# Three look-up one-hots in phase B of a graph network kernel, all made by VectorE

## What was changed

All three look-up one-hots of three steps are made by VectorE, each in one comparison. ScalarE makes none, and its two constants, its tile `k_far` and the semaphore between its two activations go away. The comparison for step k + 2 stands at the start of step k on VectorE, ahead of the look-up of step k + 1.

```diff
         def turned(l, quad, i):
-            if i % 3 == 0:
-                return k_onehot[0], l * (QUADS + 1) + (quad + (i // 3 + 1))
-            return k_onehot[1], l * (2 * QUADS + 1) + (quad * 2 + (2 * (i // 3) + i % 3))
+
+            return k_onehot, l * (K_STEPS + 2) + (quad * 3 + (i + 1))
...
-                def look_onehot(b, i):
-
-
-                    c, k = i % 3, b * 6 + i
-                    sem, n = turned(l, b * 2, i)
-                    act.wait_ge(*columns_in(l, b, i))
-                    act.wait_ge(sem, n - 1)
-                    a.activation(k_far, k_cols[c], ACT.Abs, bias=minus_part[:, :]).then_inc(k_away, 1)
-                    if not isinstance(k, int):
-                        act.wait_ge(k_rows, l * (2 * (K_STEPS + 2)) + (k - 2) * 2)
-                    act.wait_ge(k_away, n)
-                    a.activation(look_t[c], k_far, ACT.Relu, bias=one[:, :], scale=-1.0).then_inc(sem, 1)
-
-                look_onehot(0, 1)
                 with act.Fori(0, B_BODIES) as b:
                     for i in range(6):
-                        if i % 3 != 1:
-                            look_onehot(b, i + 2)
-
                         act.wait_ge(k_xin[i % 3], (l * QUADS + (b * 2 + (i // 3 + 1))) * 16)
...
                 look_onehot(0, 0)
+                look_onehot(0, 1)
                 for c in range(PIECES):
...
                             build_onehot(g_hot, row_lo[:, ds(at_g, U)]).then_inc(g_w, 1)
-                            look_onehot(b, i + 2)
+                        look_onehot(b, i + 2)
                         look_up(i + 1, k + 1, next_at)
```

More of the change, by code:

```diff
@@ L143, in build @@
         eps = sb("eps", [PARTS, 1], F32)
-        one = sb("one", [PARTS, 1], F32)
-        minus_part = sb("minus_part", [PARTS, 1], F32)
         x_cur = sb("x_cur", [PARTS, NB, HID], F32)
@@ L233, in build @@
         k_cols = [in_p3([U, PARTS], BF16) for _ in range(3)]
-        k_far = in_p3([U, PARTS], BF16)
         picked = in_p3([U, NB], F32)
@@ L275, in build @@
         k_colin, k_xin, k_o = ([sem(f"{name}{c}") for c in range(3)] for name in ("k_colin", "k_xin", "k_o"))
-        k_away = sem("k_away")
-        k_onehot = [sem("k_onehot_dve"), sem("k_onehot_act")]
+        k_onehot = sem("k_onehot")
         k_rows, k_sel, k_wt, k_w, k_xs, g_xs, k_acc = (
@@ L734, in _ @@
             v.memset(eps[:, :], 1e-5)
-            v.memset(one[:, :], 1.0)
             v.memset(band[:, 0:PARTS - 1], 0.0)
@@ L743, in _ @@
             link(v.tensor_copy(part_f[:, :], part_i[:, :]))
-            v.tensor_scalar(minus_part[:, :], part_f[:, :], -1.0, None, ALU.mult)
             v.tensor_scalar(down, iota_f[:, :], -1.0, float(PARTS - 1), ALU.mult, ALU.add)
```

## The program it belongs to

```python
for l in range(N_LAYERS):                     # 3
    f1 = relu(x[row] @ nb_W[l] + nb_b[l])
    f2 = relu(x[col] @ self_W[l] + self_b[l])
    h = relu(concatenate([f1, f2], axis=1) @ att1_W[l] + att1_b[l])
    log_alpha = (h @ att2_W[l] + att2_b[l])[:, 0]
    mask = clip(sigmoid(log_alpha) * (ZETA - GAMMA) + GAMMA, 0.0, 1.0)
    rowsum = segment_sum(mask, row, num_segments=n) + 1e-06
    d_inv_sqrt = clip(rowsum ** (-0.5), 0.0, 10.0)
    vals = mask * d_inv_sqrt[row] * d_inv_sqrt[col]
    x = segment_sum(vals[:, None] * x[col], row, num_segments=n)
    out = out + x
x = layernorm(features + out)
```

## Baseline

| | before |
|---|---|
| time, median of 3 | 12388.22 us |
| time of the profiled execution | 12391.2 us |
| its span | 12389.4 us |
| PE, matmul, busy | 6557.2 us (53%) |
| DVE busy | 7282.2 us (59%) |
| ACT busy | 2931.4 us (24%) |
| POOL busy | 6159.0 us (50%) |
| chain that ended last | DVE 36%, PE 24%, another core or an unknown queue 21%, issue 15%, ACT 1% |

### Its profile

One profiled execution on the slowest core, in us unless ns is written; L12 is line 12 of the kernel. 1 busy time (PEld: TensorE's weight loads), 2 busy tenths in 40 slices (PEclk: granted clock), 3 DMA queues, 4 the chain that ended last, 5 costly groups with the idle time before them and its releaser, 6 DMA issues.

```text
span 12389.4 us, 207350 instructions
## 1 busy us (share of the span) xinstructions
PE 6557.2 (53%) x44721; PEld 5781.3 (47%) x44722; DVE 7282.2 (59%) x29682; ACT 2931.4 (24%) x7919; POOL 6159.0 (50%) x6324
## 2 busy tenths in 40 slices
PE   2154444444488874444444468885444444447886
PEld 1143343334477653443334356664334334336775
DVE  8855555555566655555555556665555555555656
ACT  0021111111155541111111135553111111115554
POOL 0056666666533336666666643334666666653332
PEclk6565555555577775555555567876555555557777
DMA  0022222222333332222222233332222222233322
GB/s 17 4 63 58 57 56 57 58 57 57 69 83 83 83 75 57 57 57 58 57 57 57 57 79 83 83 83 66 57 58 56 58 56 57 58 60 87 84 78 76
DMA packets 924898, 778.05 MB, mean 63 GB/s; under 512 B 697636, under 2 KB 700996, under 8 KB 924868
## 3 DMA queue, kind: packets, MB, share of 16 engines
q0 software_dynamic: 199680, 368.45, 13.4%
q1 hardware_dynamic: 725188, 409.31, 12.7%
HBM read 620.19 MB, written 157.08 MB: 63 GB/s over the span
## 4 chain that ended last, share of the span: by engine, by line
DVE 36%; PE 24%; another core or an unknown queue 21%; issue 15%; ACT 1%; DVEq 1%; POOL 0%; DMA 0%; ACTq 0%; SPq 0%; POOLq 0%
PE bank L464 12%; DVE onehots L903 11%; PE bank L569 6%; PE bank L574 3%; DVE hidden L922 3%; DVE hidden L920 3%; DVE small L925 2%; DVE mask L937 2%; DVE acc L803 2%; DVE acc L804 2%; DVE small L932 1%; DVE small L936 1%; PE bank L537 1%; DVE small L931 1%
## 5 line engine op out<-in xcount | busy, mean ns | idle before, releaser
L537 PE MATMUL bank<-p_all,onehot_t 128*128 x10032 | 2301.5, 424 | 3125.3 <-ACT onehot_t L648 2386.9
L537 PEld LDWEIGHTS bank<-p_all,onehot_t 128*128 128x128 f32 x10032 | 2186.7, 330 | 3341.0 <-issue 3341.0
L438 POOL DMA_INDIRECT got<-qx_table,index x2496 | 2379.0, 953 | 1475.0 <-issue 751.4
L451 POOL DMA_INDIRECT got<-y_table,index x1248 | 1269.6, 1017 | 2215.4 <-ACT index L707 1769.3
L648 ACT CAST onehot_t<-bank 128x1024 f32<-128x1024 bf16 x630 | 637.6, 1012 | 5445.2 <-remote 4580.1
L438 POOL DMA_INDIRECT g_hot<-qx_table,index x1248 | 1268.7, 1017 | 1109.1 <-ACT index L663 721.8
L973 DVE SCALAR_TENSOR_TENSOR p_all<-iota_b,col_hi,bank 128x104 f32<-128x104 bf16 x3768 | 960.1, 319 | 1157.9 <-remote 653.6
L903 DVE TENSOR_SCALAR onehots<-iota_b,rows_now 128x128 bf16<-128x128 bf16 x5040 | 921.2, 267 | 1072.5 <-remote 912.4
L438 POOL DMA_INDIRECT k_hot<-qx_table,index x1248 | 1190.6, 954 | 473.3 <-issue 373.6
L903 DVE TENSOR_SCALAR onehots<-iota_b,rows_b 128x128 bf16<-128x128 bf16 x5016 | 887.6, 270 | 748.1 <-remote 584.8
L464 PE MATMUL bank<-mask,onehots 128*128 128x3 bf16 x4992 | 574.2, 180 | 1412.3 <-issue 763.3
(11 more groups left out here) (163 smaller groups left out, 9644.9 us busy)
## 6 DMA issues: line engine op xcount, KB each, us to landing
p_all<-col_rows SPq DMA_DIRECT2D x474, 256.0 KB
kept_x<-got SPq DMA_DIRECT2D x312, 256.0 KB
k_x<-kept_x SPq DMA_DIRECT2D x312, 256.0 KB
got<-qx_table,index POOLq DMA_INDIRECT x2496
kept_x<-g_hot SPq DMA_DIRECT2D x156, 256.0 KB
p_all<-kept_x SPq DMA_DIRECT2D x156, 256.0 KB
g_hot<-qx_table,index POOLq DMA_INDIRECT x1248
k_hot<-qx_table,index POOLq DMA_INDIRECT x1248
```

Source lines behind the costliest of these rows:

```text
L438: pool.indirect_dma_start(got[j][:, k, :], None, qx_table, bass.IndirectOffsetOnAxis(ap=index[j][:, k:k + 1], axis=0)).then_inc(a_got[j], 16)
L451: pool.indirect_dma_start(got[j][:, k, 0:HID], None, y_table, bass.IndirectOffsetOnAxis(ap=index[j][:, k:k + 1], axis=0)).then_inc(g_got[j ...
L537: last = mm(bank_p[h][:, k, :], onehot_t[h][:, k, :], p_all[:, ds(ids[k], 1), :].rearrange("p o d -> p (o d)"), start=True, stop=True)
```

## Timing with the edit

Slower: a run takes 0.82% more time than it did.

The kernel after took 12488.74 us, the median of 8 runs (12469.75 to 12494.41), against 12385.87 us for the kernel before (12369.49 to 12402.21, 8 runs): a ratio of 1.0082, 95% interval 1.0071 to 1.0093. It is slower by 103 us, where 2 us were forecast. The profiled executions have spans of 12493.7 and 12389.4 us.

A forecast was written before the change was run, and what follows sets the result against it. The prediction took TensorE's work and "issue" time to bound phase B. It counted 5 us gained from ScalarE's removed activations against 7 us lost to VectorE's comparisons, net 2 us slower: 12390 us, 8 times in 10 between 12340 and 12440 us.

The forecast's parts named there:

- That TensorE holds most of the chain in phase B: In the 800 us read of phase B, TensorE's work and "issue" time set the pace, VectorE and ScalarE about 1% each or less.
- The prices: In the 800 us window, ScalarE loses 164.7 us of activations; VectorE gains 72 comparisons of 481 ns, 34.6 us.
- 5 us were counted for the removal of ScalarE's activations: TensorE's waits for ScalarE's rows in phase B: removing all would give 28 us; 5 us of gain was counted.
- they fall into that wait: VectorE's two new comparisons, at the start of a step, fall into its wait for TensorE ahead of the look-up (6.1 us).
- 7 us were counted for them: Added comparisons on VectorE: a fifth exposed, 0.2 us in each of 156 bodies, costs 30 us; 7 us of loss was counted.
- the reading of the "issue" gaps: Gaps of 0.4 to 1.0 us between TensorE's matmuls hold it, so it reaches ScalarE's earlier scaled rows later still.
- The strongest way to the slower side: VectorE passes both comparisons on to the weights: 0.96 us in 156 bodies, 150 us, 12538 us; slower by over 0.2%: 0.24.

## Afterwards

### Why the prediction was wrong

The cause of the 103 us: the comparison that VectorE makes in the step with k mod 3 = 2 stands between the start of GpSimd's gather and the build of `k_hot`. It pushes that build from 2.33 to 2.72 us after the gather's start, past the gather's third call. The build then no longer holds that call (0.94 us instead of 1.87), the signal of TensorE's sum of the gathered rows comes at 11.5 us instead of about 5 us after the gather's start, and bodies of 21.0 us become bodies of 23.1 us: 67 of 144 bodies (a body is one gather and the three look-up steps beside it) were in the fast form before, 9 after. With the comparison moved behind the build, the kernel took 12351.38 us, below the 12386.72 us of the kernel before. With only this comparison given to VectorE and the other left to ScalarE it took 12523.15 us beside the same 12386.72 us. With everything left in place and the gather started later by a longer copy on ScalarE, it took 12520.92 us where the kernel after took 12649.65 us beside it.

Point by point:

- That TensorE holds most of the chain in phase B was right: its work and its "issue" time have 87% of the chain from 3700 to 4500 us before, 93% after. But the prediction read this from 110 us, where VectorE's lines add up to 2.1% and not to "about 1%"; over the 800 us an unknown releaser has 6.0% of the chain before, in waits of up to 8.0 us, and these are where VectorE waits for late signals.
- The prices were right: 483 ns for a comparison, against 481 ns in the rows of before. TensorE's wait for ScalarE's rows gave back next to nothing in the kernel after (6.5 to 5.1 us in 800). But 5 us were counted for the removal of ScalarE's activations, and that was too little: with them left out and their one-hots made nowhere the kernel was 102 us faster, by more bodies of the fast form (93) and a shorter slow form (22.76 us), and with VectorE making these one-hots, one of them behind the build, it was still 35 us faster.
- The step that failed: the two added comparisons were said to fall into VectorE's wait for TensorE ahead of the look-up, "they fall into that wait", and 7 us were counted for them; they cost about 100 us. The step looked at one wait, VectorE's 6.1 us ahead of the look-up. The comparison in the step with k mod 3 = 0 does fall into a wait: alone on VectorE it left the kernel at 12365.43 us beside 12386.72 us. The other one comes 0.4 us after the gather's start, where VectorE works without a gap for another 4 us, and all that it does there begins 0.4 us later.
- Behind it stands the reading of the "issue" gaps. They were taken as TensorE's own and as a cushion that would hide changes elsewhere. With the gather left out they nearly vanish and a body falls from 23.0 to 15.5 us, so they belong to the gather, and how many there are depends on what VectorE does to GpSimd's calls. The trace of the kernel before showed a hint: a call that takes 1.87 us stands beside calls of 0.95, and bodies of 20.9 and 23.1 us follow each other in the same stretch; the prediction worked with the mean, 22.2 us.
- The strongest way to the slower side was named with 150 us, by both comparisons passed on to the weights. Its direction was right and its size half too large, but its mechanism was not the one, so the nearness is luck: one comparison of the two makes all of the loss, and the kernel with both, one of them moved, is faster than the kernel before.

On the held call the page "SBUF — State Buffer" of the Trainium skill (section "SBUF: two separate sides") says that VectorE and GpSimd share a pair of ports under an exclusive lock, that a VectorE instruction with two inputs in SBUF takes part in it against a GpSimd instruction that reads SBUF, and that the one that starts first has the pair for its whole length and blocks the other. The build of `k_hot` has two such inputs, and a call reads its index from SBUF. For a call behind a build the traces agree: the third call takes 1.87 us when the build begins ahead of it. For a build behind a call they do not: in the kernel after 130 builds of `k_hot` began while a call was running, and they took 1.21 to 1.23 us, as long as alone. Here the build holds the call and a running call does not hold the build.

What stays open is why a gather keeps TensorE's signals back, and why a pause between its calls lets them out. The runs show that it happens (signal at 11.5 us without a held call; in the median 4.4 to 5.3 us with one in the kernels that had 67 or more such bodies; at 2.5 to 2.7 us where GpSimd stood idle for 2.2 us ahead of the second call) and that it ends with the gather, not what it goes through. It is also open why the slow bodies of the kernel before nearly always follow a fast one.

### What to carry to other kernels

Where a stage repeats, measure single bodies before taking their mean: two forms of one body, 21 and 23 us here, mean that a small shift can be worth more than the work that it moves. Before work is put on an engine between the start of a software-issued gather and the next large operation, ask which call of the gather that operation now meets; the same 0.48 us was free behind the build and cost about 0.8% ahead of it. "Issue" gaps of one engine that come and go with another engine's DMA calls, as here, are a wait, and no cushion.

### What the runs showed of the hardware

- While GpSimd issues eight indirect DMA calls (about 10 us), TensorE's semaphore updates can arrive up to 9 us after the matmul that makes them (recorded at 4017.73 us, updated at 4026.89 us), and its register instructions, 0.04 us in the median, take up to 0.7 us in the kernel after and 1.3 us in the kernel before. Without the gather no update came later than 0.29 us after its matmul, and no register instruction took over 0.13 us (3400 to 4100 us, phase B of the first layer).
- A pause between two calls goes with an early update: 0.29 us after the matmul where GpSimd stood idle for 2.2 us between the first and the second call (8 bodies of the kernel after), about 3 us after it where the third call was held (recorded at 2.28, updated at 5.25 us after the gather's start, medians of the kernel before), about 9 us after it otherwise.
- A call that begins while the build of `k_hot` runs ends 0.82 us after the build's end (91 calls of the kernel before and 136 of the kernel after, 0.81 to 0.83 us in all of them). A build that begins while a call runs takes its usual 1.22 us (130 of them in the kernel after).
- The granted clock of TensorE was higher where it was kept busy: 1.00, the upper level of 2.4 GHz throughout, in the stretches without the gather, where TensorE was busy for 96% of the time; in the stretches of 200 us of the kernel after between 3700 and 4500 us it was 0.76 to 0.80, with TensorE busy for 76% of them.
- The gather costs 7.5 us per body of 23.0 us in the kernel after, and over 1000 us of the whole (11409.97 us without it, one execution, beside 12497.33 us of the kernel before), though from 3700 to 4500 us GpSimd was busy for 271 of 800 us and the DMA engines for 28 to 30% of the time.
